# Sums of the softmax on four column tiles, from two partial key sums per head

## The edit

GpSimd makes two additions per head, key tiles 0 + 1 and 2 + 3, into two partial sums. TensorE sums both by matmuls with 32 columns of ones as the stationary operand and 256 moving columns, accumulated over the two partial sums, on four column tiles (two halves of the queries for each of two heads). The sums stand in four blocks of 32 equal rows of 256 columns; VectorE takes the reciprocal of all 128x256, and one row of each block is stored. On TensorE the sums move to directly behind the weighing, and the second key score tile to behind the query projection; ScalarE's second exponential follows it. On VectorE the reciprocal moves ahead of the row maxima 2 and 3, and the scaling of `po` behind them. The ring for x has four chunks in place of eight.

```diff
+    QR = P // 4
...
-        x_in = sb("x_in", [P, 2, CH, D])
+        x_in = sb("x_in", [P, CH, D])
...
-        lat_tok = sb("lat_tok", [P, 2, CH, R + 2])
+        lat_tok = sb("lat_tok", [P, 2, CH, R])
...
-        key_sum = sb("key_sum", [P, 2, T])
+        key_sum = sb("key_sum", [P, 2, 2, T])
...
-        inv_den = sb("inv_den", [P, 2, T // R])
+        inv_den = sb("inv_den", [P, T // 2])
+        ones = sb("ones", [P, QR])
...
@@ -178,7 +180,7 @@
-        x_loaded = [[sem(f"x_loaded{b}{c}") for c in range(CH)] for b in range(2)]
+        x_loaded = [sem(f"x_loaded{c}") for c in range(CH)]
         w_loaded = sem("w_loaded")
...
@@ -377,9 +379,9 @@
             def load_x(s, c):
-                if s.c >= 2:
-                    sp.wait_ge(xn_done, s.plus(-2).n(CH, c + 1))
-                sp.dma_start(x_in[:, s.c % 2, c, :], x[s.value(), c * P:(c + 1) * P, :]).then_inc(x_loaded[s.c % 2][c], 16)
+                if s.c:
+                    sp.wait_ge(xn_done, s.plus(-1).n(CH, c + 1))
+                sp.dma_start(x_in[:, c, :], x[s.value(), c * P:(c + 1) * P, :]).then_inc(x_loaded[c], 16)
...
@@ -416,7 +418,7 @@
                     sp.wait_ge(inv_done, m.n(1, 1))
-                    sp.dma_start(inv_rows[m.c % 2].rearrange("v (p j) -> (v p) j", p=R), inv_den[:, m.c % 2, :]).then_inc(inv_stored, 16)
+                    sp.dma_start(inv_rows[m.c % 2], inv_den[0:P:QR, :]).then_inc(inv_stored, 16)
                 u = t.plus(1)
...
@@ -426,7 +428,7 @@
                     for v in range(2):
                         sp.dma_start(inv_b[v * R:(v + 1) * R, :],
-                                     inv_rows[m.c % 2, v:v + 1, :].broadcast_to([R, T])).then_inc(inv_spread, 16)
+                                     inv_rows[m.c % 2, 2 * v:2 * v + 2, :].rearrange("k q -> (k q)").unsqueeze(0).broadcast_to([R, T])).then_inc(inv_spread, 16)
...
@@ -502,23 +504,18 @@
                     times_blocks(w[0:rows, :], ratio, w_small[q % 4][0:rows, 1, 0:cols // BLOCK]).then_inc(wq_done, 1)
-            def add_keys(t, kc):
-
-                total, last = key_sum[:, t.c % 2, :], probs[:, t.c % 2, kc, :]
-                pool.wait_ge(exp_done, t.n(CH, kc + 1))
-                if kc == 1:
-                    if t.over(2).any():
-                        pool.wait_ge(den_psum, t.over(2).n())
-                    first = probs[:, t.c % 2, 0, :]
-                else:
-                    pool.wait_ge(sum_step, t.n(CH - 1, kc - 1))
-                    first = total
-                pool.tensor_tensor(total, first, last, ALU.add).then_inc(sum_step, 1)
+            def add_keys(t, half):
+
+                pool.wait_ge(exp_done, t.n(CH, 2 * half + 2))
+                if t.over(2).any():
+                    pool.wait_ge(den_psum, t.over(2).n())
+                pool.tensor_tensor(key_sum[:, t.c % 2, half, :], probs[:, t.c % 2, 2 * half, :], probs[:, t.c % 2, 2 * half + 1, :],
+                                   ALU.add).then_inc(sum_step, 1)
             def slot(t):
                 w = t.plus(-1)
                 if w.within(SLOTS):
-                    add_keys(w, 3)
+                    add_keys(w, 1)
                 m = split_pair(t)
...
@@ -569,8 +566,7 @@
                     weights(t, 1)
                 if t.within(SLOTS):
-                    add_keys(t, 1)
-                    add_keys(t, 2)
+                    add_keys(t, 0)
             lead_slots(slot)
...
@@ -601,8 +597,8 @@
                         if t.over(2).any(CH, kc + 1 - CH):
                             act.wait_ge(pv_done, t.over(2).n(CH, kc + 1 - CH))
-                        if kc == 0 and t.any(CH - 1, 1 - CH):
-                            act.wait_ge(sum_step, t.n(CH - 1, 1 - CH))
+                        if kc == 0 and t.any(2, -2):
+                            act.wait_ge(sum_step, t.n(2, -2))
                         act.activation(probs[:, t.c % 2, kc, :], st[kc % 2][:, :], ACT.Exp).then_inc(exp_done, 1)
...
@@ -646,7 +642,6 @@
                     act.activation(on_hi[:, m.c % PAIRS, :], on[:, :], ACT.Copy).then_inc(on_hi_done, 1)
                 exp(0)
-                exp(1)
                 m = q_pair(t)
...
@@ -656,6 +651,7 @@
                             act.wait_ge(q_hi_placed[u], m.n(2 * 16))
                     act.activation(qp_hi[:, :], m1[:, :], ACT.Copy).then_inc(q_hi_done, 1)
+                exp(1)
                 exp(2)
...
@@ -776,6 +772,29 @@
                         dve.wait_ge(hq_done, t.n(1, -1))
                     scales(h, h_small[:, t.c % 2, :, :], h_scales, t)
+                m = q_pair(t)
+                if m is not None:
+                    dve.wait_ge(q_hi_done, m.n(1, 1))
+                    if m.any():
+                        for u in range(2):
+                            dve.wait_ge(q_lo_placed[u], m.n(16))
+                    dve.tensor_tensor(qp_lo[:, :], m1[:, :], qp_hi[:, :].bitcast(F32), ALU.subtract).then_inc(q_lo_done, 1)
+                m = weighed_pair(t)
+                if m is not None:
+
+                    dve.wait_ge(den_psum, m.n(1, 1))
+                    if m.any(1, -1):
+                        dve.wait_ge(inv_stored, m.n(16, -16))
+                    dve.reciprocal(inv_den[:, :], m2[:, 0:T // 2]).then_inc(inv_done, 1)
+                d = down_chunk(t)
+                if d is not None:
+
+                    a = acc[:, d.over(CH).c % 2, d.c % CH, :]
+                    dve.wait_ge(res_loaded[d.c % CH], d.over(CH).n(16, 16))
+                    dve.wait_ge(down_psum, d.n(1, 1))
+                    dve.tensor_tensor(a, m0[:, 0:D], a, ALU.add).then_inc(down_taken, 1)
+                max_rows(t, 2)
+                max_rows(t, 3)
                 m = scaled_pair(t)
...
@@ -785,29 +804,6 @@
                         dve.wait_ge(on_lo_done, m.n())
                     dve.tensor_tensor(on[:, :], po[:, :], inv_b[:, :], ALU.mult).then_inc(on_done, 1)
-                m = q_pair(t)
-                if m is not None:
-                    dve.wait_ge(q_hi_done, m.n(1, 1))
-                    if m.any():
-                        for u in range(2):
-                            dve.wait_ge(q_lo_placed[u], m.n(16))
-                    dve.tensor_tensor(qp_lo[:, :], m1[:, :], qp_hi[:, :].bitcast(F32), ALU.subtract).then_inc(q_lo_done, 1)
-                d = down_chunk(t)
-                if d is not None:
-
-                    a = acc[:, d.over(CH).c % 2, d.c % CH, :]
-                    dve.wait_ge(res_loaded[d.c % CH], d.over(CH).n(16, 16))
-                    dve.wait_ge(down_psum, d.n(1, 1))
-                    dve.tensor_tensor(a, m0[:, 0:D], a, ALU.add).then_inc(down_taken, 1)
-                max_rows(t, 2)
-                max_rows(t, 3)
-                m = weighed_pair(t)
-                if m is not None:
-
-                    dve.wait_ge(den_psum, m.n(1, 1))
-                    if m.any(1, -1):
-                        dve.wait_ge(inv_stored, m.n(16, -16))
-                    dve.reciprocal(inv_den[:, m.c % 2, :], m2[:, 0:T // R]).then_inc(inv_done, 1)
                 if n is not None:
...
@@ -1035,17 +1031,16 @@
                 m = weighed_pair(t)
                 if m is not None:
-                    s = m.over(PAIRS)
                     if t.plus(-2).within(SLOTS) or t.plus(1).within(SLOTS):
                         turned_taken(t)
                     else:
                         m2_free(t.plus(-1))
-                    pe.wait_ge(sum_step, m.n(2 * (CH - 1), 2 * (CH - 1)))
-                    for j in range(T // R):
-                        for v in range(2):
-                            last = pe.matmul(m2[v * R:(v + 1) * R, j:j + 1],
-                                             key_sum[:, v, :].rearrange("p (q j) -> p q j", j=T // R)[:, :, j],
-                                             lat_tok[:, s.c % 2, 0, R:R + 1], start=True, stop=True)
+                    pe.wait_ge(sum_step, m.n(4, 4))
+                    for half in range(2):
+                        for k in range(4):
+                            last = pe.matmul(m2[k * QR:(k + 1) * QR, 0:T // 2], ones[:, :],
+                                             key_sum[:, k // 2, half, k % 2 * T // 2:(k % 2 + 1) * T // 2],
+                                             start=(half == 0), stop=(half == 1))
                     last.then_inc(den_psum, 1)
...
@@ -1059,8 +1054,8 @@
                 turn(t)
                 weigh(t)
+                weights_sum(t)
                 key_scores(t, 0)
-                key_scores(t, 1)
                 if q_pair(t) is not None:
...
@@ -1073,6 +1068,7 @@
                     limbs(m1[:, :], [(wqk_hi[:, k, cols], wqk_lo[:, k, cols], xt_hi[:, b, k, :], xt_lo[:, b, k, :])
                                      for k in range(KD)]).then_inc(q_psum, 1)
+                key_scores(t, 1)
                 d = down_chunk(t)
...
@@ -1086,7 +1082,6 @@
                 query_scores(t, 2)
                 query_scores(t, 3)
-                weights_sum(t)
```

(10 more changed lines are left out.)

## The program it belongs to

```python
def _L0_attn_ref(x, Wq, Wkv_down, Wk_up, Wv_up, Wo):
    q = (x @ Wq.T).reshape(b, t, N_HEADS, HEAD_DIM)
    kv_latent = x @ Wkv_down.T
    k = (kv_latent @ Wk_up.T).reshape(b, t, N_HEADS, HEAD_DIM)
    v = (kv_latent @ Wv_up.T).reshape(b, t, N_HEADS, HEAD_DIM)
    scores = jnp.einsum('bqhd,bkhd->bhqk', q, k) * HEAD_DIM ** (-0.5)
    attn = jax.nn.softmax(scores, axis=-1)
    out = jnp.einsum('bhqk,bkhd->bqhd', attn, v)
    return out.reshape(b, t, N_HEADS * HEAD_DIM) @ Wo.T

xn = _layernorm(x, axis=-1)
x = x + _L0_attn_ref(xn, ...) + _L0_ffn_ref(xn, ...)   # _L0_ffn_ref: silu(gate) * up, then down, on FP4 grids
```

## Baseline

| | before |
|---|---|
| time, median of 3 runs | 1680.28 us (1679.09 to 1684.63) |
| profiled execution: its time / its span | 1681.53 us / 1679.7 us |
| mean granted TensorE clock, share of full speed | 0.935 |
| TensorE matmul busy | 1557.5 us (93%) |
| VectorE busy | 1052.3 us (63%) |
| ScalarE busy | 716.5 us (43%) |
| GpSimd busy | 1214.2 us (72%) |

### One profiled run, no edit

How to read it: one execution, slowest core, us unless ns; L and a number is a source line. 1 busy time by engine, 2 the same in 40 slices (tenths; PEclk the granted TensorE clock), 3 DMA queues, 4 the chain that set the end, 5 groups by cost and what they waited for, 6 DMA issues and landing times.

```text
span 1679.7 us, 28564 instructions
## 1 busy us (share of the span) xinstructions
PE 1557.5 (93%) x9446; PEld 1214.1 (72%) x9446; DVE 1052.3 (63%) x2472; ACT 716.5 (43%) x1574; POOL 1214.2 (72%) x1336
## 2 busy tenths in 40 slices
PE   1489999999999999999999999999999999999997
PEld 1366787777778777777877777777777777787676
DVE  7677666666666666666566656756666675655452
ACT  3444444344444444444444443434444443444332
POOL 7568867777787777778687776868777776765664
PEclk9789999989999899999999998999999999998998
DMA  3022222221222122122122212212222221221210
GB/s 111 22 54 62 64 60 52 73 56 49 69 64 62 47 76 61 41 71 64 52 58 76 59 50 65 61 48 64 67 54 52 77 63 46 58 61 42 55 51 26
DMA packets 82273, 98.27 MB, mean 59 GB/s; under 512 B 21712, under 2 KB 48848, under 8 KB 82128
## 3 DMA queue, kind: packets, MB, share of 16 engines
q1 hardware_dynamic: 82128, 96.45, 22.2%
HBM read 37.16 MB, written 8.65 MB: 27 GB/s over the span
## 4 chain that ended last, share of the span: by engine, by line
PE 71%; DMA 9%; DVE 7%; ACT 4%; issue 3%; SPq 3%; POOL 2%; POOLq 0%; DVEq 0%; ACTq 0%
PE m L869 28%; PE po L1030 13%; PE m L1046 8%; PE mx L969 7%; DMA inv_b<-inv_rows 7%; PE st L997 6%; PE st L998 4%; PE m L981 2%; DMA q_hi<-qp_hi 2%; DVE qp_lo L794 1%; DVE row_max L721 1%; SPq L423 1%; SPq L428 1%; ACT neg_max L622 1%; PE m L985 1%
## 5 line engine op out<-in xcount | busy, mean ns | idle before, releaser
L606 ACT ACTIVATE probs<-st 128x512 f32<-128x512 f32 x512 | 279.7, 593 | 425.6 <-PE st L998 425.4
L721 DVE TENSOR_REDUCE row_max<-mx 128x1 f32<-128x512 f32 x512 | 328.2, 682 | 136.7 <-PE mx L969 135.8
L516 POOL TENSOR_TENSOR key_sum<-key_sum,probs 128x512 f32<-128x512 f32 x256 | 328.7, 1284 | 37.8 <-ACT probs L606 1.8
L1030 PE MATMUL po<-probs,lat_tok 128*64 128x512 f32 x1024 | 233.8, 598 | 0.0
L969 PE MATMUL mx<-lat,q_hi 128*128 128x512 f32 x512 | 188.6, 437 | 46.9 <-DVE row_max L721 32.0
L997 PE MATMUL st<-q_hi,lat 128*128 128x512 f32 x512 | 232.0, 453 | 0.1
L998 PE MATMUL st<-q_lo,lat 65*128 65x512 f32 x512 | 213.5, 417 | 0.0
L614 ACT ACTIVATE hid<-m 128x352 f32<-128x352 f32 x128 | 59.4, 464 | 319.8 <-PE m L869 319.8
L533 POOL TENSOR_TENSOR h_norm<-h_norm,h_magic 128x352 f32<-128x352 f32 x128 | 110.0, 859 | 115.3 <-ACT h_magic L633 115.3
L869 PE MATMUL m<-wgu_hi,xt_hi 128*128 128x352 f32 x512 | 180.4, 352 | 1.9 <-DVE acc L801 1.0
L526 POOL TENSOR_TENSOR on_lo<-on,on_hi 128x512 fp32r<-128x512 f32 x64 | 81.7, 1277 | 137.6 <-ACT on_hi L647 137.6
(11 more groups left out here) (179 smaller groups left out, 3511.4 us busy)
## 6 DMA issues: line engine op xcount, KB each, us to landing
q_hi<-qp_hi SPq DMA_DIRECT2D x256, 128.0 KB, 2.3
q_lo<-qp_lo SPq DMA_DIRECT2D x128, 128.0 KB, 2.3
inv_b<-inv_rows SPq DMA_DIRECT2D x128, 128.0 KB, 2.9
x_in<-in_L_attn_x_dram SPq DMA_DIRECT2D x64, 128.0 KB, 2.3
acc<-in_L_attn_x_dram SPq DMA_DIRECT2D x64, 128.0 KB, 2.1
out_dram<-acc SPq DMA_DIRECT2D x32, 256.0 KB, 2.9
q_lo<-neg_max SPq DMA_DIRECT2D x128, 2.0 KB
inv_rows<-inv_den SPq DMA_DIRECT2D x64, 4.0 KB, 1.4
```

The source lines that it names most:

```text
L516: pool.tensor_tensor(total, first, last, ALU.add).then_inc(sum_step, 1)
L606: act.activation(probs[:, t.c % 2, kc, :], st[kc % 2][:, :], ACT.Exp).then_inc(exp_done, 1)
L721: dve.tensor_reduce(row_max[:, u.c % 2, qc:qc + 1], mx[qc % 2][:, :], AX.X, ALU.max).then_inc(mx_taken, 1)
L1030: last = pe.matmul(po[v * R:(v + 1) * R, :], lat_tok[:, s.c % 2, kc, 0:R], probs[:, v, kc, :], start=(kc == 0), stop=(kc == CH - 1))
```

## Measured

Run time went down by 10.1%.

| | before | after |
|---|---|---|
| time, median | 1679.68 us (1666.06 to 1684.63, 4 runs) | 1507.65 us (1506.8 to 1509.24, 4 runs) |
| ratio | | 0.8989 (95% interval 0.8935 to 0.9042) |
| profiled execution: its time / its span | 1681.53 / 1679.7 us | 1509.24 / 1507.4 us |
| mean granted clock | 0.935 | 0.984 |

The page of after: span, and busy time of each engine.

The account below looks back on a forecast made before the run. The prediction took TensorE, busy for 93% of the span, to bound the kernel. It summed 1680 - 100 (clock) - 45 (sums) + 48 (reciprocal) = 1583 us, said 1575 us for a short wait filled, range 1530 to 1630 us.

Parts of the forecast that it names:

- That TensorE bounds the kernel and GpSimd's third addition is off the path: Whole kernel: TensorE, busy for 93% of the span, sets the time; the third addition on GpSimd is off the path.
- The clock: TensorE's granted clock: most falls to 0.50 after blocks of sums vanish with the new passes, 100 us saved.
- The sums: Block of sums on TensorE: 16 passes of 256 columns replace 32 short ones, 0.3 to 1.2 us per pair, 45 us saved.
- The reciprocal: VectorE, ahead of the last two row maxima: 8 to 256 columns, half of 1.5 us extra charged, 48 us over 64 pairs.
- Waits: TensorE: the second key score tile behind the query projection fills a short wait, taking the sum from 1583 to 1575 us.

## Looking back

### Why the prediction was right in direction and too slow

The main cause of the gain is the form of the sums on TensorE. The kernel went from 1680 to 1508 us. In place of 32 passes with one moving column there are 16 passes with 256, on four column tiles (a pass is one record of the trace, two to a float32 matmul). With this form alone, in the old order, the kernel took 1550.24 us: the block went from 2.02 to 1.00 us at 64 places, and of the 43 falls of the clock between 100 and 1648 us, the steady part, one was left. The new order alone, with the old sums, took 1576.95 us. The two gains, 130 and 103 us, add up to some 60 more than the 172 measured, since both remove falls of the clock and a fall can be removed only once: the form saved 85 us of the 87 that the falls cost, the order 56, so 54 are counted twice. The form is the larger part by either count: ahead of the order it gave 130 us, on top of it 69.

- **That TensorE bounds the kernel and GpSimd's third addition is off the path: right.** TensorE is busy for 93% of the span before and after. With a third addition put back on GpSimd, 158 us of work, the kernel took 1512.65 us, 5 us more.
- **The clock, forecast at 100 us: measured 85.** That most falls come of the block of one-column passes was right: 38 of the 43 falls in the steady part follow one, and with the new passes at the old place none did. The size was taken from the mean clock over the whole span, and some 22 us of that (109 less the 87 of the steady part) belong to the start and the end, which the change does not touch. It was also not true that each block brings a fall: 38 of the 63 in that part did. With the old block moved directly behind the weighing, and nothing else but its reciprocal, 25 were left and the kernel took 1627.75 us.
- **The sums, forecast at 45 us, about the middle between two and four tiles at a time (0.3 to 1.2 us for each of 64 pairs, whose middle makes 48): measured 65.** The block takes 1.00 us; the prediction gave 0.9 for four tiles at a time and 1.8 for two. The Trainium skill, in "TensorEngine Tiling (Array Packing)", section "Theoretical Speedup", gives up to 2 times for a dimension of 64 and up to 4 times for 32. The trace agrees nearly: a pass of 256 columns costs 1.00 / 16 = 63 ns on four tiles, where the weighing's rate on two tiles makes 114 (3.65 / 16 / 2), 1.8 times as much, where the page's two figures would make it 2.
- **The reciprocal, charged with 48 us: measured 6. This is the step that failed.** Its length was right (1.7 us forecast, 1.76 measured). Wrong was to put half of the extra on the path, because it stands ahead of row maxima for whose banks TensorE waits. With the reciprocal cut back to 8 columns the kernel took 1501.38 us, 6 us less than with 256. The long reciprocal fills time in which VectorE would stand waiting: with the short one VectorE waits 71.0 us for the query scores, with the long one 0.6, and of the 96 us of work that the cut took off VectorE 88 came back as its idle time. TensorE waits 1.4 us in all for row maxima with either.
- **Waits, forecast at 8 us less: 22 less with the reciprocal's 6 in them, so some 28 less, an estimate.** (With the short reciprocal TensorE's idle time was 1499.8 - 1403.4 = 96.4 us, 26 below the 122.2 of before.) The 8 us stood for the second key score tile; on the move of the scaling of `po` the prediction put nothing. Before, that scaling waited for a transfer with the row maxima behind it. With that one move in the old kernel it took 1639.78 us, 40 us less, and TensorE's idle time went from 122.2 to 1644.2 - 1541.2 = 103.0 us.

The errors add up: 42 (reciprocal) + 20 (sums) + 20 (waits) - 15 (clock) = 67 us, from 1575 to 1508. So the direction and the mechanism on TensorE were right, and the largest error is a cost that was charged without asking whether VectorE had idle time at that place.

### What to carry to other kernels

Look for matmuls with one moving column in a kernel bound by TensorE: here they cost as much each as passes of 256 columns on four column tiles, and behind 38 of 63 blocks of them the dense work that followed ran at half the clock for some microseconds. What helped here was to swap the operands, so that the ones are stationary and the data moves, and to spread the narrow outputs over column tiles. Before charging work added to another engine, look at what that engine waits for at that place: added work in front of a consumer cost little where the engine would have stood waiting (6 us of 99 here). An operation that waits for a transfer belongs behind the operations that another engine needs, not ahead of them (that one move was worth 40 us in the old kernel).

### What the hardware showed unexpectedly

- One pass with a single moving column (64 columns of weights, two tiles) cost as much as one with 256 moving columns (32 columns of weights, four tiles): 2.02 / 32 = 63 ns and 1.00 / 16 = 63 ns.
- The clock fell behind blocks in which TensorE was not idle: 38 of 43 falls followed a block of one-column passes, and ahead of 37 of them the trace shows no idle time of TensorE over 0.15 us in the 8 us before the block or in the block. Each of the five other falls began within a microsecond of the end of an idle time of TensorE of 1.6 to 1.8 us ahead of the query scores. The Trainium skill, in "TensorE: Matmul & The Clock Gate", section "Why this matters for your kernels", names idle gaps between matmul bursts as what lowers the clock, but gaps longer than any of these; so the five falls agree with it in kind and not in length, and the 37 behind a busy TensorE are not covered by it.
- How often the clock fell differed with the order, at the same 32 passes: they were followed by 38 falls between query scores and key scores, by 25 directly behind the weighing, and by 17 there with the rest of the new order. At one and the same place it also differed from stretch to stretch (0 of 14 blocks in a row, then 7 of 9), so something else has a part, which no run here shows.
- The reciprocal on VectorE costs (1758 - 207) / 248 = 6.3 ns a column from 8 to 256 columns.
